# Dividing 16-head attention outputs between two 32x32 block transposes on VectorE instead of turning sums back on TensorE

### What is the reference?

```python
# first layer, on n = rmsnorm(x); second layer, on q from x, k and v from a context, with biases and a mask
q, k, v = [(n @ w.T).reshape(B, S, 16, 16) for w in (wq, wk, wv)]
probs = softmax(einsum('bqhd,bkhd->bhqk', q, k) / sqrt(16), axis=-1)
out = einsum('bhqk,bkhd->bqhd', probs, v).reshape(B, S, 256)
h = x + out @ wo.T
```

### Which lines change?

VectorE transposes the sums from PSUM into SBUF in 32x32 blocks, each of which puts queries on partitions and a head's 17 rows along them. It divides there, writing both heads of a pair side by side, and after every second quad transposes back into the layout that the projection reads. TensorE's turns (BACK, OMT, O1T) and ScalarE's copies of them and of the sums go away, as do eight awake transposes in the last body of the first layer. ScalarE takes over the copies XTU and VM. `end_sum` is placed one step earlier on VectorE.

```diff
 # VectorE
 def head_out(H, Q):
-    H.W.full(v, Q, BACK)
-    sums = H.W.ps(BACK)[:, :, 0:P].rearrange("p t (g n) -> p t g n", n=32)
-    v.reciprocal(rrq[:], sums[:, :, :, HD]).then_inc(inv_m, 1)
-    v.wait_ge(inv_m, H.before + Q + 1)
+    n = H.before + Q
+    H.W.full(v, Q, SUMS)
+    need(v, o_scaled, n)
+    H.W.copy(v.transpose(turned_o, H.W.ps(SUMS)[:, 0, :]), SUMS)
+    H.W.out(v, Q, SUMS)
+    by_row = turned_o.rearrange("p (c k) -> p c k", k=32)
+    v.reciprocal(rrq[:], by_row[:, :, HD]).then_inc(inv_m, 1)
+    v.wait_ge(inv_m, n + 1)
+    need(v, o_ok, n // 2)
     j, e = Q % NQ // 2, Q % 2
-    for t in range(T2):
-        o = On[:, t, P * j:P * j + P].rearrange("p (g two n) -> p g two n", two=2, n=HD)[:, :, e, :]
-        ins = v.tensor_tensor(o, sums[:, t, :, 0:HD], rrq[:, t, :].unsqueeze(2).broadcast_to([P, 4, HD]), ALU.mult)
-    H.W.copy(ins, BACK)
+    v.tensor_tensor(scaled_o.rearrange("p (c e k) -> p c e k", e=2, k=HD)[:, :, e, :], by_row[:, :, 0:HD],
+                    rrq[:].unsqueeze(2).broadcast_to([P, S // 32, HD]), ALU.mult).then_inc(o_scaled, 1)
+    if e == 1:
+        v.wait_ge(o_scaled, n + 1)
+        v.transpose(H.oT_of(Q)[:, j, :], scaled_o).then_inc(o_ok, 1)
...
-                    if cross and i == 3:
-                        FA.full(v, b - 1, XTU)
-                        FA.copy(v.tensor_copy(tT[:], FA.ps(XTU)[:]), XTU)
...
-                    if route and i == 3:
+                    if route and i == 2:
                         end_sum(b - 2)
...
 # ScalarE: copy_sums(HA, ..), copy_sums(HC, ..), copy_w(FA, b - 2, OMT, nT[:]), copy_w(FC, b - 1, O1T, oT) are gone
+                    if has(b - 1) and i == 3:
+                        copy_w(FA, b - 1, XTU, tT[:])
...
+                        WA.full(a, b - 1, VM)
+                        WA.copy(a.activation(Vmh[:, :, :, 0:HD], WA.ps(VM)[:].rearrange("p t (h n) -> p t h n", n=HD), ACT.Copy), VM)
...
 # TensorE: all turn_back(..), turn(FA, b - 2, OMT, On), turn(FC, b - 1, O1T, On), awake_in(WA, .., SUMS, 4) are gone
                     if route and i == 1:
-                        WA.out(pe, 4 * (b - 2) + 3, BACK)
-                        turn(FA, b - 2, OMT, On)
-                    if route and i == 2:
-                        FA.out(pe, b - 2, OMT)
+                        pe.wait_ge(o_ok, 2 * (b - 1))
                         lin(FA, b - 2, PROJ, nT, wom)
...
                     if has(b - 1):
-                        FC.out(pe, b - 1, O1T)
-                        lin(FC, b - 1, PROJ1, oT, wo1)
+                        pe.wait_ge(o_ok, 2 * B + 2 * b)
+                        lin(FC, b - 1, PROJ1, oT1[(b - 1) % 2], wo1)
```

More of the change, by code:

```diff
@@ L155, in build @@
         rrx = sb("rrx", [P, T2])
-        rrq = sb("rrq", [P, T2, NQ])
+        rrq = sb("rrq", [P, S // 32])
+        turned_o, scaled_o = On[:, 0, :], On[:, 1, :]
         W1s = QT[:].rearrange("p h n -> p (h n)").rearrange("p (t f) -> p t f", t=D2)
@@ L173, in build @@
         QA = [probs[2][:, 0, :], probs[2][:, 1, :]]
-        OTq0, OTq1 = nT, w3[:, 0, :, 0:S]
-        oT = w3[:, 1, :, 0:S]
+        oT0, oT1 = [nT[:]], [w3[:, 0, :, 0:S], w3[:, 1, :, 0:S]]
         r5 = w3[:, 2, :, 0:S]
@@ L302, in build @@
         m_exp = sem("m_exp")
+        o_scaled = sem("o_scaled")
+        o_ok = sem("o_ok")
         l1_const = sem("l1_const")
@@ L427, in n @@
                 return self.at[c, i]
-        TURN, SUMS, BACK = 0, 1, 3
+        TURN, SUMS = 0, 1
         AV = 10
-        (ATT, P0, P1, P2, P3, X1T, P4, CTXW, XSC, OMT, PROJ, XTU, XATT, N2T, LOGIT, N1T, QM, KM, RANK) = range(10, 29)
+        (ATT, P0, P1, P2, P3, X1T, P4, CTXW, XSC, PROJ, XTU, XATT, N2T, LOGIT, N1T, QM, KM, RANK) = range(10, 28)
         VM = 30
@@ L442, in fills0 @@
                 q = 4 * (b - 1)
-                if has(b - 2):
-                    w.append((q - 1, BACK))
                 if has(b):
@@ L452, in fills0 @@
                     w.append((b - 1, VM))
-                for c, i in ((b - 1, XSC), (b - 2, OMT), (b - 2, PROJ), (b - 1, XTU), (b - 1, XATT), (b - 2, N2T),
+                for c, i in ((b - 1, XSC), (b - 2, PROJ), (b - 1, XTU), (b - 1, XATT), (b - 2, N2T),
                              (b - 2, LOGIT), (b - 1, N1T), (b - 1, QM), (b - 1, KM), (b - 2, RANK),
@@ L461, in fills0 @@
                 if has(b - 1):
-                    w += [(q, TURN), (q + 1, TURN), (q, SUMS), (q + 2, TURN), (q, BACK), (q + 1, SUMS), (q + 3, TURN),
-                          (q + 1, BACK), (q + 2, SUMS), (q + 2, BACK), (q + 3, SUMS)]
+                    w += [(q, TURN), (q + 1, TURN), (q, SUMS), (q + 2, TURN), (q + 1, SUMS), (q + 3, TURN),
+                          (q + 2, SUMS), (q + 3, SUMS)]
             return w, f
@@ L472, in chain_of @@
             return FA if 4 <= n < 8 else WA
-        (X3T, ROUTE, Q1H, V1, SSM, O1T, PROJ1, K0H, UP3, X5T) = range(0, 20, 2)
+        (X3T, ROUTE, Q1H, V1, SSM, PROJ1, K0H, UP3, X5T) = range(0, 18, 2)
         (K1H, DOWN1, UP0, UP1, UP2, X4T, Q0H, DOWN0) = range(1, 17, 2)
@@ L490, in fills1 @@
                              (b + 1, SSM), (b - 2, UP0),
-                             (b - 1, O1T), (b - 2, UP(b - 2, 1)), (b - 1, PROJ1), (b - 2, UP2),
+                             (b - 2, UP(b - 2, 1)), (b - 1, PROJ1), (b - 2, UP2),
                              (b + 1, X4T), (b - 2, UP3), (b + 1, Q0H), (b - 1, X5T), (b - 2, DOWN0)):
@@ L497, in build, with __init__, oT_of @@
         FC = Listed(F_BANK, f_filled, f_copied, fills1(), FA.end)
-        WC = Work(W_BANK, w_filled, w_copied, (1, 2), WA.end)
+        WC = Work(W_BANK, w_filled, w_copied, (1, 1), WA.end)
         class Heads:
[L502 to L506, removed]
+            def __init__(self, W, V, ring, oT, before):
+                self.W, self.V, self.ring, self.oT, self.before = W, V, ring, oT, before
+            def oT_of(self, Q):
+                return self.oT[Q // NQ % len(self.oT)]
+        HA = Heads(WA, (VmP, VmP), ring0, oT0, 0)
+        HC = Heads(WC, VL, ring1, oT1, QUADS)
         block = ctx.enter_context(nc.Block())
@@ L857, in copy_w @@
                 W.copy(a.activation(dst, W.ps(i)[:], ACT.Copy), i)
-            def copy_sums(H, Q):
-                H.W.full(a, Q, SUMS)
-                H.W.copy(a.activation(H.OTq[:, Q % 2, :], H.W.ps(SUMS)[:, 0, :], ACT.Copy), SUMS)
             def exp_whole(Q):
@@ L885, in first_phase @@
                 for i in range(H0 + 3):
-                    if has(b - 2) and i == 0:
-                        copy_sums(HA, 4 * (b - 2) + 3)
                     if has(b - 2) and i == 6:
                         copy_w(FA, b - 2, N2T, nT[:])
+                    if has(b - 1) and i == 3:
+                        copy_w(FA, b - 1, XTU, tT[:])
                     if has(b - 1) and i == 8:
@@ L897, in first_phase @@
                         exps(H0 * b + i, i)
-                    if has(b - 2) and i == 1:
-                        copy_w(FA, b - 2, OMT, nT[:])
                     if has(b - 1) and i == 1:
@@ L938, in second_phase @@
                     keys_out(5)
-                if heads:
-                    copy_sums(HA, q)
                 if has(b + 1):
@@ L950, in second_phase @@
                     copy_p(b + 1, P1)
-                if heads:
-                    copy_sums(HA, q + 1)
                 if has(b + 1):
@@ L960, in second_phase @@
                     exp_whole(q + 3)
-                    copy_sums(HA, q + 2)
                 if has(b):
@@ L1034, in _ @@
             for b in BODIES:
-                if quad(4 * b - 2):
-                    copy_sums(HC, 4 * b - 2)
                 if has(b + 1):
@@ L1046, in _ @@
                     masked_half(b, Q1H, 1, qq, (bqe, bqo), (evens, odds))
-                if quad(4 * b - 1):
-                    copy_sums(HC, 4 * b - 1)
                 if has(b):
@@ L1053, in _ @@
                     ffn_up(b - 2, 0)
[L1055 to L1058, removed]
                 if has(b - 2):
@@ L1064, in _ @@
                     ffn_up(b - 2, 2)
-                if has(b):
-                    copy_sums(HC, 4 * b + 1)
                 if has(b + 1):
@@ L1173, in weighted @@
                 H.W.fill(ins, SUMS)
-            def turn_back(H, Q):
-                H.W.out(pe, Q, SUMS)
-                H.W.free(pe, Q, BACK)
-                for t in range(T2):
-                    ins = pe.transpose(H.W.ps(BACK)[:, t, 0:P], H.OTq[:, Q % 2, t * P:(t + 1) * P], ident[:])
-                H.W.fill(ins, BACK)
             def ahead(n):
@@ L1242, in first_phase @@
                         WA.fill(ins, AV + k)
-                    if route and i == 0:
-                        turn_back(HA, 4 * (b - 2) + 3)
                     if cross and i == 0:
@@ L1358, in second_phase @@
                     turn_max(HA, q + 2)
-                    turn_back(HA, q)
                 if b == B:
@@ L1371, in second_phase @@
                     turn_max(HA, q + 3)
-                    turn_back(HA, q + 1)
                 if following:
```

(28 more changed lines are left out.)

### What does the profiler show before the change?

The page is one execution under the profiler, slowest core; times in us unless marked ns, Lnnn a source line. Parts: engine busy times, 40 slices in busy tenths (PEclk is TensorE's granted clock), DMA queues, the critical chain, the costliest instruction groups (busy, mean ns, idle before and its releaser), DMA issues. The chain is left out here.

```text
span 1251.7 us, 21146 instructions
## 1 busy us (share of the span) xinstructions
PE 1158.6 (93%) x7460; PEld 844.5 (67%) x7460; DVE 599.7 (48%) x2148; ACT 512.2 (41%) x1297; POOL 193.3 (15%) x261
## 2 busy tenths in 40 slices
PE   7999999999999999989799999997788999999986
PEld 6777777777777777666556655665455666667765
DVE  3254656555464646544511211213657666676531
ACT  4354545354545545324122222221245545554641
POOL 0101121201121121311100000003322132321010
PEclk9999999999999999999999999999779999999999
DMA  6202002020202002035311111112111233133222
GB/s 215 72 5 68 19 26 76 26 77 18 76 26 77 13 29 87 18 126 186 119 45 43 43 50 44 43 48 67 43 49 36 93 115 114 58 99 99 77 89 89
DMA packets 56056, 84.61 MB, mean 68 GB/s; under 512 B 9618, under 2 KB 38674, under 8 KB 54802
## 3 DMA queue, kind: packets, MB, share of 16 engines
q1 hardware_dynamic: 52882, 74.87, 18.4%
q0 software_dynamic: 3072, 8.39, 2.1%
HBM read 62.69 MB, written 20.55 MB: 66 GB/s over the span
## 5 line engine op out<-in xcount | busy, mean ns | idle before, releaser
L1087 PE MATMUL bank<-s_w,s_tT 128*128 x312 | 140.4, 593 | 0.9 <-ACT s_tT L981 0.9
L1008 ACT ACTIVATE s_w<-bank,s_mcol 128x256 f32<-128x256 f32 x256 | 97.2, 488 | 51.3 <-PE bank L1087 51.1
L2005 DVE CUSTOM_DVE_ANT_0 s_w<-bank,s_ki 128x256 f32<-128x256 f32 x256 | 90.6, 420 | 21.2 <-PE bank L1087 21.1
L1087 PEld LDWEIGHTS bank<-s_w,s_tT 128*128 128x128 f32 x312 | 56.2, 190 | 57.1 <-issue 57.1
L839 ACT ACTIVATE s_probs<-bank,s_nmax 128x256 f32<-128x256 f32 x128 | 59.5, 471 | 83.0 <-DVE s_nmax L1827 83.0
L1087 PE MATMUL bank<-s_xT,s_wq 128*128 128x256 f32 x336 | 85.2, 396 | 3.4 <-ACT s_xT L857 2.3
L1087 PEld LDWEIGHTS bank<-s_xT,s_wq 128*128 128x128 f32 x336 | 63.2, 198 | 14.9 <-issue 4.0
L1087 PE MATMUL bank<-s_probsT,s_V 128*128 128x256 f32 x256 | 68.5, 391 | 2.5 <-ACT s_probsT L911 1.5
L1087 PE MATMUL bank<-s_KT,s_QT 128*128 128x256 f32 x256 | 66.6, 384 | 1.1 <-ACT s_probs L839 1.1
L1827 DVE TENSOR_REDUCE s_nmax<-bank 128x2 f32<-128x512 f32 x64 | 44.1, 688 | 44.3 <-PE bank L1087 43.7
L1087 PE MATMUL bank<-s_wo,s_OT 128*128 128x256 f32 x256 | 60.4, 385 | 0.7 <-ACT s_OT L915 0.7
(11 more groups left out here) (300 smaller groups left out, 2357.5 us busy)
## 6 DMA issues: line engine op xcount, KB each, us to landing
s_w<-in_w SPq DMA_DIRECT2D x24, 512.0 KB, 5.4
s_x<-rows_by_expert SPq DMA_DIRECT2D x39, 128.0 KB, 2.0
expert_out<-s_nT SPq DMA_DIRECT2D x39, 128.0 KB, 1.7
s_QT<-in_W SPq DMA_DIRECT2D x16, 256.0 KB, 3.1
s_OT<-in_W SPq DMA_DIRECT2D x4, 1024.0 KB, 6.0
s_w<-in_W SPq DMA_DIRECT2D x16, 256.0 KB, 3.1
s_w<-in_W SPq DMA_DIRECT2D x4, 1024.0 KB, 6.2
s_cT<-in_cT SPq DMA_DIRECT2D x14, 256.0 KB, 2.7
```

Source lines behind the costliest of these rows:

```text
L1008: ins = a.activation(ring1[4 * (Q % 2) + g][:, t, :], hs_ps[g][:, t, :], ACT.Exp, bias=mcol[:, c, t:t + 1])
L1087: return pe.matmul(o, l, rh, start=(k == 0), stop=(k == n - 1))
L2005: ins = v.tensor_tensor_reduce(junk[g][:, t, :], hs_ps[g][:, t, :], mask1[:], -1.0, BIG, ALU.add, ALU.min, nmp[Q % 2][:, t, 32 * g + spare ...
```

### How fast was the old version?

| | |
|---|---|
| median of 3 runs | 1253.85 us (1252.64 to 1256.18) |
| profiled execution | 1253.47 us, span 1251.7 us |
| busy share of the span | PE 93%, PEld 67%, DVE 48%, ACT 41%, POOL 15% |
| mean granted TensorE clock | 0.978 of full speed |
| division of a quad on DVE (L1698, L1703) | a reciprocal of 200 ns and two multiplies of 219 ns |
| DVE copies of XTU and VM (L1807, L1870) | 692 ns each, 8 of each |

### What did the forecast say?

TensorE was taken as the bound: turns (22 us), awake transposes, waits and layer ends gave about 27 us at most. A quarter to a third of the gain lost in the second layer left 20 us: 1234 us, 8 in 10 within 1224 to 1245.

### Faster or slower?

The edit saved 1.4% of the run time.

The changed kernel takes 1236.92 us, median of 3 runs (1235.51 to 1239.05); the ratio to before is 0.9864, 95% interval 0.9832 to 0.9896. Its profiled execution took 1235.51 us with a span of 1233.7 us and a mean granted TensorE clock of 0.972 (before: 0.978).

What follows compares the result with a forecast made beforehand.

Steps and rivals of the forecast that it cites:

- TensorE sets the pace and the removed work comes off nearly whole: Both layers: TensorE busy 77.36 and 76.06 of 80 us, so its removed turns, 22 us, should shorten the run nearly fully.
- The waits that go with the turns: On TensorE, the turn back's wait for ScalarE's copy of the sums, put at 2.5 us in all.
- VectorE's new cost: On VectorE, 0.45 us more per quad, 29 us in all, 18 us net of copies moved to ScalarE, mostly in idle time.
- The rival, transposes at twice a copy's time: On VectorE, block transposes cost 0.6 us more per quad, 38 us against 27, giving about 1265 us; chance of slower 0.06.
- A quarter to a third of the gain to be lost: Second layer: some maxima end just as TensorE wants them, so that fraction of the gain goes and 20 us remain.
- the removed awake transposes: On TensorE, eight removed transposes at about 0.11 us each, giving 0.9 us.
- the shorter ends of the layers: Chains running alone at the end of either layer lose a copy, a turn and a copy, perhaps 2 us together.

### Why the prediction came out at the right time, with steps of it wrong

The prediction was 1234 us (1224 to 1245), measured 1236.92. Point by point:

**The main cause.** The kernel is faster because the first layer sheds TensorE's turns and waits: a steady body of it took 67.3 us instead of 69.9, and with the change in the first layer alone the kernel took 1231.47 us beside 1255.98 (ratio 0.9809). The change in the second layer alone made it slower, 1259.47 us beside 1254.63 (ratio 1.0051, interval 1.0030 to 1.0073).

**TensorE sets the pace and the removed work comes off nearly whole: right in the first layer, wrong in the second.** In a steady first-layer body of 69.9 us TensorE was busy 67.4 us; 1.3 us of turns went, and the body lost 2.6 us. By the distance of starts, the way the prediction priced them, a quad's turns had cost 0.22 us in both layers, and those of On 0.44 us in the first and 0.49 us in the second; the rows' own durations for the same operations were 0.38 and 0.60 to 0.66 us.

**The waits that go with the turns: right in kind, too small.** The prediction counted 2.5 us in all for the wait of the turn back for ScalarE's copy. The first layer's bodies lost 1.1 us of TensorE idle time each. Most of it is the wait of the cross-attention product for a PSUM bank (0.90 us in each of six bodies, 5.4 us in all), which ended because the projection of On, and with it VectorE's eviction of that bank, came a step earlier. Moving the two copies to ScalarE in the kernel before, and nothing else, left that wait at 5.4 us and the time where it was (1252.19 us, ratio 0.9987). Putting the eviction back at its old place in the changed kernel brought back 0.57 us of the wait in a body, 3.4 us in all, and took 1245.06 us (ratio 0.9916, an interval that overlaps the change's); at like mean granted clocks that is some 5 to 6 us over the change. That the rest of the wait went with the earlier projection is read from the order of the rows and wasn't tested alone.

**VectorE's new cost: the operations right, the sum too small.** Forecast were 425 ns for the transpose out of PSUM, about 300 ns for the multiply and 400 ns for the transpose back; measured were 441, 292 and 445 ns. With a reciprocal of 203 ns that is 441 + 203 + 292 + 445/2 = 1159 ns per quad. The forecast of 0.45 us more per quad should have been 0.49 by its own terms, and it counted the two multiplies of before at 219 ns each, though they overlap and the pair took 356 ns: the quad's division had cost 200 + 356 = 556 ns, so 0.60 us more. VectorE's busy time rose by 32 us net where 18 was forecast. Another 6 us of that is the scaling of `probs`, whose 128 operations took 398 ns each instead of 351; they did so in every kernel with the eviction of the projection a step earlier, and not with it at its old place, and why stays open. The rival, transposes at twice a copy's time, falls by these rows. The Trainium skill, in the section "The three transpose paths" of "VectorE: DVE Perf Modes", says that VectorE transposes 32x32 blocks independently and not a whole 128x128 tile. The changed kernel is laid out for that, and its trace shows the price: one operation of 441 ns for all blocks of 128x256, and a second one of 445 ns, after two quads, for the way back.

**"A quarter to a third of the gain to be lost" in the second layer: the step that failed.** The removed turns are some 11 us in each layer, and the prediction looked for the loss at the row maxima that VectorE hands to TensorE. All of the second layer's 11 us went, and 5 to 6 us more. A good part was lost at another place: VectorE divides quad 4b + 1 directly ahead of combining the next sequence, whose normalised x3 is what TensorE waits for. The time from that division's start to the combination grew from 0.51 to 1.40 us, and TensorE's wait from 0.95 to 1.88 us per body. Another 0.9 us per body lies inside four groups of matmuls, three of scores and one product, whose rows are longer in sum (6.73 us against 5.82). That may be the maxima; these rows don't name what held them. So 1.4 us of turns off and 1.8 us on make a body of 41.0 us into one of 41.4. Leaving at that place only the transpose out of PSUM, with the same work done later, brought the wait to 0.78 us and the kernel to 1227.29 us (ratio 0.9778); VectorE was as busy, so it is the place of the work and not its amount.

**The clock adds to it.** Behind this wait the changed kernel's TensorE was granted 0.50, the 1.2 GHz level, and a product of eight matmuls took 3.54 us; with the division later and the shorter wait it was granted 1.00 in the same place and the product took 1.99 us. The Trainium skill, in part 1 of "TensorE: Matmul & The Clock Gate", says that activity releases the throttle and that the throttled state is the default. The rows agree in kind: the fall comes right after 1.88 us and 1.02 us of waiting. But the length of these waits alone doesn't decide it: in the last four full bodies of the kernel before the clock fell three times behind 0.95 and 1.02 us, and stayed at 1.00 once behind 1.31 and 1.02 us. In the last four of the changed kernel it fell each time, with the division later twice. Over the runs the mean granted clock was 0.975 and 0.977 before, 0.977 with the first layer alone, 0.972 with the second alone, 0.970 and 0.969 with both, and 0.973 with both and the division later (medians). So the lower clock goes with the second layer's part; that the longer wait is what lowers it is argued and not shown.

**What the clock takes and what the waits take** can be estimated from bodies and runs at like clocks. With the division later, a body in which the clock fell took 40.4 us and one in which it didn't 38.8, so the fall costs some 1.6 us and the shorter wait gives 1.0 us against the 41.4 of the change. Where the clock was the same, 0.965, a whole run took 1233.51 us with the division later and 1241.29 us with the change: some 8 of its 10 us are there without the clock. With the second layer alone changed, five runs at 0.973 and 0.974 took 1256.65 to 1258.79 us, and four of the kernel before 1255.17 to 1256.10 us: some 2 of its 5 to 6 us are there without the clock, and the rest goes with the lower one.

**The sum came out right by luck, because two errors cancelled:** the first layer gave 24 us (1255.98 less 1231.47), about 10 more than its share of the forecast, and the second cost 5 to 6 where it was to give something. What the removed awake transposes and the shorter ends of the layers gave wasn't separated.

### What carries over to other kernels?

Where an engine is off the critical path on average, ask what it does directly after the place where it gets more work: some 0.6 us more per quad didn't show in the steady bodies of the first layer, and 0.9 us more cost its full length in the one slot of the second that stands ahead of a hand-over to the bounding engine. Split such work, and do ahead of the hand-over only what frees a buffer. And price removed matmuls by the distance of starts, then look for the waits that go with them, since a chain that gets shorter can move a later operation to an earlier slot.

### What did the runs show of the hardware?

A 32x32 block transpose of 128x256 float32 on VectorE took 441 ns from PSUM and 445 ns within SBUF, hardly more than its plain copy of that size from PSUM (425 ns). TensorE's granted clock fell to half behind a wait of 0.95 us and one of 1.02 us in three of the last four full bodies of the kernel before, and stayed at 1.00 in the other, behind 1.31 and 1.02 us; where it fell, a body took 41.0 us instead of 39.4. One kernel's time varied with it from run to run: in 17 executions the kernel before took from 1244.38 us at a mean granted clock of 0.984 to 1257.9 us at 0.975.
